# Two sends moved behind a subtraction in GpSimd's order of work

## The chip, the cores and the metric

The kernel runs on one core of a Trainium2 chip. Its engines work from queues of their own, in order, and meet only at semaphores: TensorE (matmuls, PE in the profile), VectorE (DVE), ScalarE (ACT), GpSimd (POOL) and SyncE (SP), which here only issues DMA transfers. The metric is the device time of one execution in microseconds (us), as the median of several runs.

## The reference, cut to what matters

For `x` of 16 batch rows with 256 tokens of width 128 it computes a decoder layer in three steps, each a layer norm, a function and an addition to `x`:

```python
x = x + self_attention(layernorm(x))            # 16 heads of width 8, softmax over 256 keys
x = x + cross_attention(layernorm(x), ctx, mask)  # 16 heads of width 64, 64 masked context keys
x = x + experts(layernorm(x))                   # 8 experts, width 512, gelu; the best 2 of each token
```

`experts` weights the two chosen experts of a token by a softmax over their two router values. All is float32.

## The kernel before, in words

The batch rows go through a pipeline that is written out by hand. Every engine runs the same loop `for j in range(-6, NB + 5)`; one pass of it is called a block here, and named by its `j`. In block `j` several rows are at work in different steps: `l = j + 4` is being projected for the self attention, `a = j + 2` has its attention scores, `bb = j + 1` its second layer norm and its cross scores, `d = j` its cross-attention probabilities and output, and `c = j - 1` its routing. The order of the calls in each engine's loop is the order in that engine's queue. A call for a row outside of 0 to 15 does nothing. So the work thins out at the end: in block 14 there is no row left for the attention scores (`a` would be 16), in block 15 none for the cross scores.

The experts' part works on tiles of 256 token slots, each for one expert. `scatter(c)` (line 1580) writes the normalized tokens of a row, by indirect DMA from GpSimd, into DRAM, sorted by expert. SyncE loads a tile and its weights. For each tile TensorE turns it (`turn_s`, L601), ScalarE copies the high part (`keep_s`, L900), VectorE computes the low part (`split_s`, L1357), TensorE multiplies by the first weights (`up`, L349 to L351), ScalarE applies gelu (L910), TensorE multiplies by the second weights (`down`, L648 and L650), and ScalarE copies the result (`keep_y`, L919). VectorE computes where each token's result goes (`place_rows`, L1347 and L1350). `send_back` (L1590) then writes the result with two indirect DMAs on GpSimd, one for each 128 tokens. The rows form two groups, of 10 and 6. When the first group is sorted, 21 of its tiles run beside the attention of the last rows: 3 tiles in block 11, 4 in blocks 12 and 13, and 5 in blocks 14 and 15. They are `t[0]` to `t[4]` of a block. The other tiles come after the loop.

For the softmax of the cross attention VectorE adds the mask and takes the maxima of each half of a row (`masked`, L1207 and L1211). GpSimd subtracts them (`sub_max(d + 1, m)`, L1537, m = 0 or 1), ScalarE takes the exponential (`exp_b`, L885), VectorE sums (`sum_p`, L1218) and inverts the sums, and in the next block GpSimd multiplies (`weigh_p`, L1545). The other steps of GpSimd's loop: `weigh_experts(c)` (L1552 to L1560, five tiny instructions for the two weights of a token's experts), `split_rest(l)` (L1488 and L1490, parts of the projections), `root_a` and `root_b` (the roots of the three layer norms; `root_b(d, 1)`, L1497 to L1505, is that of the third one), `mask_keep`, `add_bo` (L1521) and `rest_a` (L1513, the low part of the cross attention's keys).

In a block's beginning ScalarE's queue holds, in this order: `keep_s(t[0])`, `apply_x3(d - 1)` (the third normalization, L776, which waits for `root_b`), `keep_s(t[1])`, `keep_attn_t`, `keep_x3t`, `keep_s(t[2])`, the gelu of `t[0]`. The last entries of the block before are `exp_b(d + 1, 0)`, the attention's exponentials (L848), `keep_y(t[4])` and `exp_b(d + 1, 1)`. TensorE's queue holds in a block's beginning the turning of `t[0]` and `t[1]`, `up(t[0])`, `turn_x3`, the turning of `t[2]`, `up(t[1])`, the turning of `t[3]`, `route`, `up(t[2])`, `down(t[0])` and `rank(c)`, which waits for VectorE's `choose(c)`. TensorE's small results take turns in two buffers of PSUM (`small0`, `small1`), and a buffer is free when its reader is done.

`Waits.wait_ge` leaves out a wait for a count that the engine has waited for already. The changed function is `gpsimd_program`.

Of the kernel before, what the change touches and what calls it, by code (L numbers as in the profile page):

```python
# [144 lines left out]
def program(nc, stack, x, ctx_t, mask, attn_w, xq, xk, xv, xo, xbias, bo, w_router, w1, w2, b2, out):  # L145
# [131 lines left out]
    def inside(b):  # L277
        return 0 <= b < NB
# [28 lines left out]
    def tile_at(j, k):  # L307

        before_it = sum(BESIDE.get(i, 0) for i in range(j))
        return before_it + k if k < BESIDE.get(j, 0) else None  # L310
# [1140 lines left out]
    def gpsimd_program(eng):  # L1451
# [17 lines left out]
        def root_a(b):  # L1469
            if not inside(b):  # L1470
                return
            po.wait_ge("const_v", 6)
            po.wait_ge("moments_a", 2 * b + 2)
            po.wait_ge("xn", b)
            eng.tensor_tensor(rstd_a[:, :], moments_a[:, :, 1], eps_col[:, :], ALU.add).then_inc(sem["rstd_a"], 1)
            eng.tensor_tensor(shift_a[:, :], moments_a[:, :, 0], minus_one[:, :], ALU.mult).then_inc(sem["rstd_a"], 1)
            po.wait_ge("rstd_a", 4 * b + 1)
            eng.tensor_tensor(rstd_a[:, :], rstd_a[:, :], minus_half[:, :], ALU.pow).then_inc(sem["rstd_a"], 1)
            po.wait_ge("rstd_a", 4 * b + 3)
            eng.tensor_tensor(shift_a[:, :], shift_a[:, :], rstd_a[:, :], ALU.mult).then_inc(sem["rstd_a"], 1)  # L1480

        def split_rest(b):
            if not inside(b):
                return
            part = [parts[:, k, :, :].rearrange("p c s -> p (c s)") for k in range(NPIECE)]
            po.wait_ge("parts_out", 96 * b)
            po.wait_ge("rest", b + 1)
            eng.tensor_copy(part[1], rest[:, :]).then_inc(sem["part1"], 1)  # L1488
            po.wait_ge("part1", b + 1)
            eng.tensor_tensor(part[2], rest[:, :], part[1], ALU.subtract).then_inc(sem["part2"], 1)  # L1490

        def root_b(b, k):
            if not inside(b):
                return
            po.wait_ge(f"moments_{k + 2}", 2 * b + 2)
            po.wait_ge(f"xn{k + 2}", b)
            eng.tensor_tensor(rstd_b[:, k, :], moments_b[:, k, :, 1], eps_col[:, :], ALU.add).then_inc(  # L1497
                sem[f"rstd_{k + 2}"], 1)
            eng.tensor_tensor(shift_b[:, k, :], moments_b[:, k, :, 0], minus_one[:, :], ALU.mult).then_inc(
                sem[f"rstd_{k + 2}"], 1)  # L1500
            po.wait_ge(f"rstd_{k + 2}", 4 * b + 1)
            eng.tensor_tensor(rstd_b[:, k, :], rstd_b[:, k, :], minus_half[:, :], ALU.pow).then_inc(
                sem[f"rstd_{k + 2}"], 1)
            po.wait_ge(f"rstd_{k + 2}", 4 * b + 3)
            eng.tensor_tensor(shift_b[:, k, :], shift_b[:, k, :], rstd_b[:, k, :], ALU.mult).then_inc(  # L1505
                sem[f"rstd_{k + 2}"], 1)

        def rest_a(b):
            if not inside(b):
                return  # L1510
            po.wait_ge("xs_ps", 2 * b)
            po.wait_ge("a_hi", b + 1)
            eng.tensor_tensor(a_lo[:, :], a_b, f32(a_hi[:, :]), ALU.subtract).then_inc(sem["a_lo"], 1)  # L1513
# [19 lines left out]
        def sub_max(b, m):  # L1533
            if not inside(b):
                return
            po.wait_ge("max_b", 2 * b + m + 1)
            eng.tensor_tensor(s_b[:, m, :, :], s_b[:, m, :, :],  # L1537
                              max_b[:, m, :].unsqueeze(2).to_broadcast([P, NX, T2]), ALU.subtract).then_inc(
                sem["sub_b"], 1)

        def weigh_p(b, m):
            if not inside(b):
                return
            po.wait_ge("rec_step", 2 * b + 2)
            eng.tensor_tensor(s_b[:, m, :, :], s_b[:, m, :, :],  # L1545
                              rec_b[:, m, :].unsqueeze(2).to_broadcast([P, NX, T2]), ALU.mult).then_inc(sem["p_b"], 1)

        def weigh_experts(b):
            if not inside(b):
                return  # L1550
            po.wait_ge("choose_step", 2 * b + 1)
            eng.tensor_tensor(gate[:, 0, :], top_v[:, :, 1], top_v[:, :, 0], ALU.subtract).then_inc(sem["gate_step"], 1)  # L1552
            po.wait_ge("gate_step", 4 * b + 1)
            eng.tensor_tensor(gate[:, 1, :], euler[:, :], gate[:, 0, :], ALU.pow).then_inc(sem["gate_step"], 1)
            po.wait_ge("gate_step", 4 * b + 2)
            eng.tensor_tensor(gate[:, 0, :], gate[:, 1, :], one[:, :], ALU.add).then_inc(sem["gate_step"], 1)
            po.wait_ge("gate_step", 4 * b + 3)
            eng.tensor_tensor(gates[:, b, 0, :], gate[:, 0, :], minus_one[:, :], ALU.pow).then_inc(sem["gate_step"], 1)
            po.wait_ge("gate_step", 4 * b + 4)
            eng.tensor_tensor(gates[:, b, 1, :], gate[:, 1, :], gates[:, b, 0, :], ALU.mult).then_inc(sem["gate_2"], 1)  # L1560

        def name_tokens(b):
            if not inside(b):
                return
            po.wait_ge("const_token", 1)
            po.wait_ge("scatter", 64 * (b - 1))
            eng.tensor_scalar(xn3[b % 2][:, :, D + 1], token_f[:, :], b * S / NT_ALL, None, ALU.add).then_inc(
                sem["token_at"], 1)

        def scatter(b):  # L1570
            if not inside(b):
                return
            po.wait_ge("slot", b + 1)
            po.wait_ge("first", b + 1)
            po.wait_ge("token_at", b + 1)
            po.wait_ge("scatter", 64 * b)
            for m in range(ST):
                for k in range(2):
                    at = 2 * m + k
                    eng.indirect_dma_start(xs_dram[GROUP_OF[b]], bass.IndirectOffsetOnAxis(ap=slots[:, b, at:at + 1], axis=0),  # L1580
                                           xn3[b % 2][:, m, :], None, bounds_check=NE * STRIDE[GROUP_OF[b]] - 1,
                                           oob_is_err=True).then_inc(sem["scatter"], 16)

        def send_back(t):
            if t is None:
                return
            po.wait_ge("place", t + 1)
            po.wait_ge("y", t + 1)
            for m in range(ST):
                eng.indirect_dma_start(y_dram, bass.IndirectOffsetOnAxis(ap=places[t % NL][:, m:m + 1], axis=0),  # L1590
                                       y[t % NW][:, m, :], None, bounds_check=2 * NT_ALL - 1,
                                       oob_is_err=False).then_inc(sem[f"y_out_{t % NW}"], 16)

        def split_w1(e):
            po.wait_ge("w1", 16 * (e + 1))
            po.wait_ge("w1_out", 16 * e)
            eng.tensor_copy(w1_split[:, 0:FF], w1_raw[:, :]).then_inc(sem["w1_split"], 1)
            po.wait_ge("w1_split", 2 * e + 1)
            eng.tensor_tensor(w1_split[:, FF:2 * FF], w1_raw[:, :], f32(w1_split[:, 0:FF]),
                              ALU.subtract).then_inc(sem["w1_split"], 1)  # L1600

        constants()
        for j in range(-6, NB + 5):
            l, a, bb, d, c = j + 4, j + 2, j + 1, j, j - 1
            t = [tile_at(j, k) for k in range(5)]
            for e in SPLIT.get(j, ()):
                split_w1(e)
            rest_a(bb)
            root_b(bb, 0)
            weigh_p(d, 0)  # L1610
            name_tokens(c + 1)
            weigh_p(d, 1)
            scatter(c)
            root_a(l + 1)
            send_back(t[0])
            send_back(t[1])
            sub_max(d + 1, 0)
            weigh_experts(c)
            split_rest(l)
            sub_max(d + 1, 1)  # L1620
            send_back(t[2])
            root_b(d, 1)
            mask_keep(bb + 1)
            send_back(t[3])
            add_bo(bb)
            send_back(t[4])
# [215 lines left out]
    with nc.Block() as block:  # L1842
        block.tensor(tensor_program)
        block.scalar(scalar_program)
        block.vector(vector_program)
        block.gpsimd(gpsimd_program)
        block.sync(sync_program)
# [36 lines left out]
```

## Time and profile before

| | |
|---|---|
| median of 3 runs | 820.2 us (819.3 to 820.4) |
| profiled execution | 821.49 us |
| its span, first to last instruction | 819.6 us |
| mean granted TensorE clock | 0.923 |
| TensorE busy | 704.2 us, 86% |
| VectorE busy | 553.7 us, 68% |
| GpSimd busy | 473.6 us, 58% |
| ScalarE busy | 428.3 us, 52% |

The profile is of one execution, taken by the hardware profiler. Busy time is a share of the span. A line of a timeline has the start and the length in us, the engine, the line of the kernel, the operation, what it writes and reads, and in brackets how long the engine stood idle before it and what released it. An "x2" is several instructions of one form in a row, told as one. Issuing instructions and waits are not counted as busy. The sends are the lines with `DMA_INDIRECT y_dram`: their time on GpSimd is that of preparing the transfer, not that of the transfer itself.

### The profile page before, as it was taken

What the parts mean: (1) busy time and instruction counts of PE and PEld (TensorE: products, weight loads), DVE (VectorE), ACT (ScalarE), POOL (GpSimd) and SP (SyncE); (2) the same over time, 40 slices, a digit from 0 to 9 for tenths busy, and PEclk for the clock granted to TensorE, in tenths of its full rate; (3) what the DMA queues carried; (4) which work ended last, traced back from release to release, by engine and by line L of the source; (5) the groups of instructions that cost most, each with busy time, mean ns of one, the idle gap of its engine ahead of it and who ended that gap; (6) DMA issues with size and microseconds to landing.
All of it is one profiled execution on the core that took longest, in us unless ns stands there. A gap on an engine that the chain in (4) does not pass through costs nothing.

```text
span 819.6 us, 16915 instructions
## 1 busy us (share of the span) xinstructions
PE 704.2 (86%) x5793; PEld 511.2 (62%) x5793; DVE 553.7 (68%) x1253; ACT 428.3 (52%) x798; POOL 473.6 (58%) x616
## 2 busy tenths in 40 slices
PE   3586889999999988988988889999899996999991
PEld 2562537657666565565655657575757775999781
DVE  7563878888888888788888884847444534446643
ACT  1125465665665745646547375656565452655450
POOL 1202245696686877866856656667474776454442
PEclk9686989999999988989889799999998997999996
DMA  4475774848658537255245278543351554567844
GB/s 158 84 202 156 189 174 126 240 123 211 153 189 215 144 82 179 91 115 140 73 90 119 97 240 230 136 144 105 94 179 53 171 187 143 171 198 236 243 137 116
DMA packets 127433, 125.67 MB, mean 153 GB/s; under 512 B 15684, under 2 KB 104668, under 8 KB 127348
## 3 DMA queue, kind: packets, MB, share of 16 engines
q1 hardware_dynamic: 118772, 114.42, 50.8%
q0 software_dynamic: 4992, 8.48, 3.0%
q10 hardware_dynamic: 3584, 1.70, 0.7%
q8 instruction: 46, 0.75, 0.4%
q14 instruction: 39, 0.32, 0.1%
HBM read 77.64 MB, written 48.34 MB: 154 GB/s over the span
## 4 chain that ended last, share of the span: by engine, by line
PE 59%; DVE 19%; ACT 7%; issue 5%; SPq 4%; DMA 4%; ACTq 2%; POOL 1%; DVEq 0%; POOLq 0%
PE small L650 10%; DVE max_a L1134 8%; PE small L581 7%; PE sums L502 7%; PE big L489 4%; PE big L349 4%; PE big L351 4%; PE big L350 4%; PE small L567 4%; PE big L363 3%; PE big L465 2%; ACTq L841 2%; PE small L648 2%; SPq L1773 1%; DVE buffer L1207 1%
## 5 line engine op out<-in xcount | busy, mean ns | idle before, releaser
L1134 DVE TENSOR_REDUCE max_a<-big 128x4 f32<-128x1024 f32 x99 | 117.8, 1218 | 45.5 <-PE big L465 45.4
L848 ACT ACTIVATE probs<-big 128x1024 f32<-128x1024 f32 x112 | 108.7, 1031 | 70.8 <-PE big L489 70.6
L1590 POOL DMA_INDIRECT y_dram<-key_or_y,places x92 | 92.0, 1000 | 70.5 <-ACT key_or_y L919 38.6
L1580 POOL DMA_INDIRECT xs_dram<-xn,slots x64 | 64.9, 1014 | 42.4 <-DVE slots L1293 27.2
L502 PE MATMUL sums<-probs,v_cols 128*32 128x256 f32 x1024 | 85.1, 406 | 0.4 <-ACT probs L848 0.4
L650 PE MATMUL small<-setup_or_hidden 128*128 128x128 f32 x544 | 80.0, 291 | 0.0
L1537 POOL TENSOR_TENSOR buffer<-buffer,max_b 128x1024 f32<-128x1024 f32 x32 | 60.8, 1901 | 29.7 <-DVE max_b L1211 29.7
L1497 POOL TENSOR_TENSOR rstd_b<-moments_b,eps_col 128x2 f32<-128x2 f32 x32 | 6.3, 197 | 111.7 <-DVE moments_b L1178 111.7
L650 PEld LDWEIGHTS small<-setup_or_hidden 128*128 128x128 f32 x544 | 67.0, 194 | 4.7
L581 PE MATMUL small<-buffer 128*128 128x128 f32 x512 | 61.2, 278 | 0.0
L1545 POOL TENSOR_TENSOR buffer<-buffer,rec_b 128x1024 f32<-128x1024 f32 x32 | 60.8, 1900 | 0.1
L581 PEld LDWEIGHTS small<-buffer 128*128 128x128 f32 x512 | 58.4, 192 | 2.9 <-issue 2.9
L465 PE MATMUL big<-k_stack,q_stack 48*128 48x256 bf16 x396 | 40.8, 287 | 11.7 <-DMA k_stack<-parts_dram 8.0
L1236 DVE COPY buffer<-small 128x512 f32<-128x512 f32 x32 | 22.0, 688 | 38.7 <-PE small L567 38.4
L1357 DVE TENSOR_TENSOR fold_gh<-small,fold_gh 128x256 fp32r<-128x256 f32 x46 | 19.3, 420 | 42.4 <-ACT fold_gh L900 42.3
L349 PE MATMUL big<-fold_gh 128*128 128x256 f32 x128 | 41.0, 320 | 8.1 <-DVE fold_gh L1365 5.5
L567 PE MATMUL small<-ident,buffer 128*128 128x128 f32 x256 | 42.3, 303 | 5.8 <-DVE x2t_lo L1197 2.6
L489 PE MATMUL big<-q_stack,k_stack 51*128 51x256 bf16 x448 | 45.4, 283 | 1.7 <-DVE buffer L1087 0.7
L919 ACT ACTIVATE key_or_y<-small 128x256 f32<-128x256 f32 x46 | 17.7, 384 | 55.8 <-PE small L650 55.8
L910 ACT ACTIVATE setup_or_hidden<-big,setup_or_hidden 128x256 f32<-128x256 f32 x96 | 37.6, 478 | 17.3 <-PE big L351 17.2
L489 PEld LDWEIGHTS big<-q_stack,k_stack 51*128 51x128 bf16 x448 | 13.0, 95 | 47.2 <-issue 19.7
L1375 DVE SCALAR_TENSOR_TENSOR fold_w<-buffer,gates,fold_w 128x128 f32<-128x128 f32 x64 | 19.4, 350 | 32.5 <-DMA buffer<-y_dram 31.9
(276 smaller groups left out, 1905.2 us busy)
## 6 DMA issues: line engine op xcount, KB each, us to landing
fold_gh<-w_dram SPq DMA_DIRECT2D x21, 512.0 KB
setup_or_hidden<-w SPq DMA_DIRECT2D x34, 258.0 KB
buffer<-a_all SPq DMA_DIRECT2D x16, 512.0 KB, 5.9
buffer<-u_all SPq DMA_DIRECT2D x16, 512.0 KB, 3.6
u_all<-buffer SPq DMA_DIRECT2D x30, 256.0 KB, 3.6
parts_dram<-parts SPq DMA_DIRECT2D x32, 192.0 KB, 3.7
q_stack<-parts_dram SPq DMA_DIRECT2D x32, 192.0 KB, 4.3
k_stack<-parts_dram SPq DMA_DIRECT2D x32, 192.0 KB, 5.0
```

Source lines behind the costliest of these rows:

```text
L349: eng.matmul(out, w_hi, x_hi, start=start, stop=False)
L489: last = eng.matmul(ps[:, at * S:(at + 1) * S], k_stack[b % 2][rows, (h0 + k) // 2, m * P:(m + 1) * P], q_stack[b % 2][rows, (h0 + k) // 2 ...
L502: last = eng.matmul(sums[32 * k:32 * k + 32, (h0 // 4) * S:(h0 // 4 + 1) * S], v_cols[:, m, h0 + k, :], probs[u % NPROB][:, PLACE[k], :], ...
L567: last = eng.transpose(ps[:, q * P:(q + 1) * P], s_b[:, m, 2 * (q0 + q):2 * (q0 + q) + 2, :].rearrange("p h t -> p (h t)"), ident[:, :])
L581: last = eng.matmul(ps[:, m * P:(m + 1) * P], p_t[:, q, m * P:(m + 1) * P], u_b[:, q, :], start=(q == 0), stop=(q == NPAIR - 1))
L650: last = eng.matmul(ps[:, m * D:(m + 1) * D], hidden[t % 2][:, f, m * P:(m + 1) * P], w2_of(t)[:, f * D:(f + 1) * D], start=False, stop=(f ...
L848: eng.activation(probs[u % NPROB][:, :, :].rearrange("p h s -> p (h s)"), big.at("key", b, u)[:, :], ACT.Exp, scale=SCALE_A).then_inc(sem[ ...
L1134: eng.tensor_reduce(max_a[:, m, h0:h0 + 4].rearrange("p (a half) -> p half a", half=2), big.at("max", b, u)[:, :].rearrange("p (half a t) ...
L1537: eng.tensor_tensor(s_b[:, m, :, :], s_b[:, m, :, :], max_b[:, m, :].unsqueeze(2).to_broadcast([P, NX, T2]), ALU.subtract).then_inc(sem["s ...
L1545: eng.tensor_tensor(s_b[:, m, :, :], s_b[:, m, :, :], rec_b[:, m, :].unsqueeze(2).to_broadcast([P, NX, T2]), ALU.mult).then_inc(sem["p_b"], 1)
L1580: eng.indirect_dma_start(xs_dram[GROUP_OF[b]], bass.IndirectOffsetOnAxis(ap=slots[:, b, at:at + 1], axis=0), xn3[b % 2][:, m, :], None, bo ...
L1590: eng.indirect_dma_start(y_dram, bass.IndirectOffsetOnAxis(ap=places[t % NL][:, m:m + 1], axis=0), y[t % NW][:, m, :], None, bounds_check= ...
```

## The change

In GpSimd's loop the send of a block's first tile moves from before the first subtraction of maxima to behind it, and the send of its second tile moves to behind the experts' weights and the splitting of the rest, just before the second subtraction. Nothing else is changed: the same instructions run, with the same waits, in another order on one engine.

```diff
             weigh_p(d, 1)
             scatter(c)
             root_a(l + 1)
+            sub_max(d + 1, 0)
             send_back(t[0])
-            send_back(t[1])
-            sub_max(d + 1, 0)
             weigh_experts(c)
             split_rest(l)
+            send_back(t[1])
             sub_max(d + 1, 1)
             send_back(t[2])
             root_b(d, 1)
```

## Rows read from the trace of the kernel before

**Rows 1.** The page, part 4: the chain that ended last, share by engine.
```profile
PE 59%; DVE 19%; ACT 7%; issue 5%; SPq 4%; DMA 4%; ACTq 2%; POOL 1%; DVEq 0%; POOLq 0%
```

**Rows 2.** Timeline of GpSimd (start us, us, line, idle before): first subtractions, blocks 11, 14.
```profile
510.68 1.90 POOL L1537 TENSOR_TENSOR buffer<-buffer,max_b 128x1024 f32<-128x1024 f32 x1 [0.74 <-DVE max_b L1211]
...
643.25 1.90 POOL L1537 TENSOR_TENSOR buffer<-buffer,max_b 128x1024 f32<-128x1024 f32 x1 [1.97 <-DVE max_b L1211]
```

**Rows 3.** Timeline of GpSimd, blocks 14 and 15: weights, sends, roots.
```profile
647.22 0.23 POOL L1560 TENSOR_TENSOR gates<-gate,gates 128x2 f32<-128x2 f32 x1
...
649.48 1.04 POOL L1590 DMA_INDIRECT y_dram<-key_or_y,places  x1 [0.18 <-issue]
650.83 0.97 POOL L1590 DMA_INDIRECT y_dram<-key_or_y,places  x1 [0.31 <-issue]
...
652.91 0.20 POOL L1505 TENSOR_TENSOR shift_b<-shift_b,rstd_b 128x2 f32<-128x2 f32 x1
653.68 1.03 POOL L1590 DMA_INDIRECT y_dram<-key_or_y,places  x1 [0.58 <-issue]
```

**Rows 4.** Timeline of GpSimd: the second subtractions of blocks 11 to 14.
```profile
516.60 1.90 POOL L1537 TENSOR_TENSOR buffer<-buffer,max_b 128x1024 f32<-128x1024 f32 x1
...
560.62 1.90 POOL L1537 TENSOR_TENSOR buffer<-buffer,max_b 128x1024 f32<-128x1024 f32 x1 [3.12 <-DVE max_b L1211]
...
604.03 1.90 POOL L1537 TENSOR_TENSOR buffer<-buffer,max_b 128x1024 f32<-128x1024 f32 x1 [0.45 <-DVE max_b L1211]
...
647.40 1.90 POOL L1537 TENSOR_TENSOR buffer<-buffer,max_b 128x1024 f32<-128x1024 f32 x1
```

**Rows 5.** Timeline of ScalarE: the second exponentials of blocks 11 to 14.
```profile
524.40 1.06 ACT L885 ACTIVATE buffer<-buffer 128x1024 f32<-128x1024 f32 x1
...
569.11 1.06 ACT L885 ACTIVATE buffer<-buffer 128x1024 f32<-128x1024 f32 x1
...
612.95 1.06 ACT L885 ACTIVATE buffer<-buffer 128x1024 f32<-128x1024 f32 x1
...
652.41 1.05 ACT L885 ACTIVATE buffer<-buffer 128x1024 f32<-128x1024 f32 x1
```

**Rows 6.** Timeline of TensorE, the first third of block 15.
```profile
654.31 0.39 PE L349 MATMUL big<-fold_gh 128*128 128x256 f32 x1 [1.24 <-DVE fold_gh L1357]
...
658.77 0.44 PE L601 MATMUL small<-ident,fold_gh 128*128 128x128 f32 x2 [0.90 <-DMA b2p<-b_dram]
...
661.02 0.23 PE L648 MATMUL small<-b2p,ones_b 3*128 3x128 bf16 x1
```

**Rows 7.** Timeline of ScalarE, the first third of block 15.
```profile
653.62 0.87 ACT L776 ACTIVATE xn<-fold_w,shift_b,rstd_b 128x128 f32<-128x128 f32 x2
654.39 0.38 ACT L900 ACTIVATE fold_gh<-small 128x256 fp32r<-128x256 f32 x1
...
657.01 1.28 ACT L910 ACT_TABLE_LOAD   x1
658.30 1.58 ACT L910 ACTIVATE setup_or_hidden<-big,setup_or_hidden 128x256 f32<-128x256 f32 x4
659.75 0.40 ACT L900 ACTIVATE fold_gh<-small 128x256 fp32r<-128x256 f32 x1
```

**Rows 8.** Timeline of VectorE, blocks 13 to 15: a split, two placings.
```profile
571.84 0.93 DVE L1347 SCALAR_TENSOR_TENSOR place_f<-fold_gh,expert_f 128x2 f32<-128x2 f32 x1
...
625.77 1.97 DVE L1347 SCALAR_TENSOR_TENSOR place_f<-fold_gh,expert_f 128x2 f32<-128x2 f32 x1
...
654.87 0.42 DVE L1357 TENSOR_TENSOR fold_gh<-small,fold_gh 128x256 fp32r<-128x256 f32 x1 [0.16 <-ACT fold_gh L900]
```

**Rows 9.** One line's instructions (L1347): duration ns shortest, median, longest.
```profile
L1347 DVE SCALAR_TENSOR_TENSOR place_f<-fold_gh,expert_f x34: 211/216/1973, 484.8 to 794.2; 128x2 f32<-128x2 f32 x34
```

**Rows 10.** Windows (stretch, busy us of each engine, granted clock): blocks 13 to 14.
```profile
612.00:616.00 4.00, 1.92 (x13) 1.26 (x13) 1.49 (x6) 2.95 (x5) 3.90 (x3) 0.91 0.10 33
616.00:620.00 4.00, 3.95 (x17) 3.55 (x18) 2.15 (x6) 0.96 (x4) 0.10 (x1) 0.50 0.00 0
```

## The prediction

> **What bounds the kernel now.** I read the chain of waits first. TensorE and VectorE hold 78% of it and GpSimd 1% [rows 1], so a moved GpSimd instruction matters only through what it makes another engine late for. The move acts in blocks 11 to 15, the only ones with tiles beside the attention, and in blocks 11 to 14 alone is there a subtraction of maxima to be moved past (block 15 would subtract for a seventeenth batch row). The second view is therefore GpSimd's timeline in blocks 11 to 14. At each of the four first subtractions GpSimd sits idle, 0.74 us in block 11, most (1.97 us) in block 14, until VectorE's maxima come; the sends in front are finished by then [rows 2]. So the sends are not what holds the first subtraction, and its start does not come forward. They fill time in which GpSimd had nothing else to do. Third, I read the users of the second subtraction (the second exponential on ScalarE) and of the roots behind it, and fourth TensorE's timeline at the block boundaries, where those users stand in order.
>
> **The change part by part.**
>
> *Removed in front of the first subtraction: four sends (two tiles) per block.* Gain: nothing, as GpSimd then waits that much longer for the maxima. Bounds: 0 to 0, because the maxima depend on no send.
>
> *The sends put behind it.* A pair that follows a long instruction takes 2.50 us (647.40 + 1.90 = 649.30 to 650.83 + 0.97 = 651.80), and one that follows a tiny one 2.90 us, since 0.58 us stand idle before it and not 0.18 [rows 3, 4]. The weights of the experts take 2.30 us (643.25 + 1.90 = 645.15 to 647.45) [rows 2, 3]. The second subtraction of a block is thus put off by at most the two pairs, 5.0 to 5.4 us; where it waited for its own maxima, 3.12 us in block 12 and 0.45 in block 13 [rows 4], by less.
>
> *Who waits for it.* The second exponential. From the old end of the second subtraction to that exponential there are 5.9 us in block 11 (518.50 to 524.40), 6.6 in block 12, 7.0 in block 13, and only 3.1 in block 14 (649.30 to 652.41) [rows 4, 5]: there the attention scores of a further row are missing, and ScalarE comes to it early. So blocks 11 to 13 hide the delay behind ScalarE's and TensorE's other work, and block 14 does not.
>
> *Block 14, step by step.* First subtraction ends 645.15, as now. First pair: 647.65. Weights: 649.95. Second pair, behind a tiny instruction: 652.85. Second subtraction: 654.75, where it now ends at 649.30. The exponential starts at 654.8 for 652.41, +2.4 us. ScalarE runs in order: the first copy of block 15's first tile stands behind it, VectorE's split behind that, and the first `up` of block 15 moves from 654.31 to 656.7 [rows 5, 6].
>
> *The roots behind it.* Third pair 657.25; the four root instructions took 651.80 to 653.11, so they end at 658.56 and not 653.11 [rows 3]. The third normalization on ScalarE started 0.5 us after the roots, at 653.62 [rows 7]; it now starts at 658.6, +5.0. Everything behind it on ScalarE waits in line. The second tile's copy goes from 654.39 to 659.4 [rows 7]; VectorE's split starts 0.5 us behind the copy and takes 0.42, so ends at 660.3 [rows 8]; the turning of the third tile needs that result's buffer, 0.4 us: 660.7 [rows 6]; its copy 0.4: 661.1; the table load 1.28: 662.4; the first gelu at 662.4 and not 658.30, +4.1; and the fourth tile's copy 1.45 us later, 663.85 for 659.75 [rows 7]. That copy and its split (0.5 + 0.42) release the first `down`, at 664.8 and not 661.02 [rows 6]. TensorE's own waits before it (1.24 and 0.90 us [rows 6]) are within this, since I follow ScalarE's line and not a sum. **Term: +3.75 us.**
>
> *A neighbour on GpSimd.* The weighting of block 15 was free to start when the last send ended; the whole queue behind the second subtraction moves by 5.4 us. VectorE's placing of the fourth tile now falls at about 664.8, which is where the weighting begins (658.56, plus two pairs and a bias addition, is 664.7). How the two engines disturb each other is seen twice: the placing took 0.93 us in block 13, while the rest of the keys was being computed on GpSimd, and 1.97 us in block 14, under the weighting [rows 8], where it else takes 0.21 to 0.22 [rows 9]. The choice of experts and so TensorE's ranking stand behind the placing. Bounds: 0 to +1.9 us (one weighting). I take +0.6: the placing outlasted by a whole weighting ends at 666.6, and the choice then comes 0.6 us after the first `down`.
>
> The Trainium skill ("SBUF — State Buffer", Who interferes with whom) says that a VectorE instruction with two SBUF inputs and a GpSimd instruction that reads SBUF exclude each other for the whole instruction, and that generating descriptors does not exclude such a VectorE instruction. The placing has two such inputs, and the two long cases agree. By that rule a send running where the keys' rest ran costs the placing nothing; with both long cases gone the third term below would be -2.5 us for -0.3, and the whole +1.85. That is the third rival below, with the chance given there.
>
> *Blocks 11 to 13.* The same shift moves the keys' rest (behind the sends in the queue) by up to 5.4 us into the next block's start, so that it meets other VectorE work. Block 13's placing would lie under the sends: -0.7 us (0.93 to 0.21). At the two other boundaries a split of the maxima or a placing can come under it or out from under it, at most 1.8 us either way (1.97 less 0.21 [rows 8]). I take -0.3 in all: half of block 13's case, as the other two may go against it.
>
> *Queues moved past.* Block 11's splitting of the rest now comes one pair (2.5 us) later, and with it SP's stores of the parts and loads of the stacks, used only in the next block; a block is 44 us long (516.60 to 560.62 [rows 4]). SP's load of the keys waits for the keys' rest: up to 5.4 us later, for a copy near the end of the following block. The landings of the sends come 2.5 to 5.4 us later; the buffers are wanted again four tiles on. All hidden, zero.
>
> **Sum.** 3.75 + 0.6 - 0.3 = +4.05, say +4.1 us. The profiled execution: span 819.6 and 1.9 around it, 821.5 in all; so 825.6 there. The median of the runs is 820.2, 1.3 below it; **824.3 us** for the new median. Behind the first `down` of block 15 the ranking, the turning of probabilities, the last routing and the table of the second group hang on each other, so I see nothing that gives it back.
>
> **The rivals.**
> 1. *The delay is swallowed.* The order of ScalarE is refilled in block 15: TensorE had 1.24 and 0.90 us of waiting [rows 6], and if the landing of weights or another step decides there, the 5 us vanish. For it: GpSimd has 1% of the chain. Against: the roots already end only 0.5 us before their user. Time: 820.2.
> 2. *The clock falls as well.* In block 13, after a stretch with TensorE busy 1.92 of 4 us, the granted clock goes from 0.91 to 0.50, from 2.4 to 1.2 GHz, for the next [rows 10]. Block 15's start would have TensorE waiting some 4 us more. Four busy us at the lower level lose 2 us: 826.3; with the placing at its upper end 827.6. Against: the tile work hidden by ScalarE absorbs part of it.
> 3. *Faster: the placings are freed.* In blocks 13 and 14 the placing no longer meets a long GpSimd instruction, -0.7 and -1.8 us (1.97 to 0.21) [rows 8], as both lie on VectorE ahead of TensorE's next step. It decides if block 14's exponential is not late, that is if the sends cost less than the 3.1 us of room. Then 820.2 - 2.5 = 817.7. For it: the two rows. Against: the pairs' lengths are measured, and 5.4 is over 3.1.
>
> **How the numbers follow.** The forecast 0.60 (its own range 822.4 to 826.5, from the bounds 0 and +1.9 of the placing and about 1 us either way from blocks 11 to 13), rival 1 0.15, rival 2 0.17, rival 3 0.08. A measurement can tell about 0.2%, 1.64 us, from no change. Slower: forecast and clock, 0.77; same 0.15; faster 0.08. The range reaches from 820.0 (into rival 1) to 827.8 (the clock with the placing).
>
> **What would show it.** In the changed profile: first subtractions at the same distance from their maxima, with GpSimd's idle time before them grown by some 5 us; the second exponential of block 14 waiting some 2.4 us for GpSimd, where it now follows ScalarE's copy of the last tile's result directly; the third normalization of block 15 waiting for L1505 for about 5 us; ScalarE's and TensorE's timelines up to block 14 equal within 1 us. Wrong: if the third normalization does not wait, or if the first `down` of block 15 comes less than 2 us later.

## The result and the profile after

| | before | after |
|---|---|---|
| median (12 runs each, lowest to highest) | 820.42 us (816.98 to 822.61) | 827.21 us (823.92 to 831.00) |
| profiled execution, its span | 821.49, 819.6 us | 826.16, 824.3 us |
| mean granted TensorE clock | 0.923 | 0.923 |
| VectorE busy | 553.7 us | 560.3 us |

The ratio is 1.0083, 95% [1.0061, 1.0105]: 6.8 us slower (5.0 to 8.6). The sign was forecast; the size forecast was +4.1. Two executions with a granted clock far below the others (1065.66 us of the kernel before, at 0.567, and 903.69 us of the second experiment, at 0.718) are left out of all times below.

TensorE's, ScalarE's and GpSimd's busy times agree with those before within 1 us. VectorE's grew by 6.6 us, with the same instructions. That is the first sign of a loss where the prediction had put a gain of 0.3.

The profile's page after, part 4, the chain by engine, for [rows 1]:

```profile
PE 51%; DVE 19%; issue 8%; SPq 7%; ACT 6%; DMA 3%; POOL 2%; ACTq 2%; DVEq 0%; POOLq 0%
```

GpSimd has 2% where it had 1%. The chain from 652 to 668 us shows where a good part of the second one comes from (start us, us, engine, what is written, line):

```profile
651.70 1.93 POOL buffer L1537
...
653.80 0.99 POOL y_dram L1590
...
655.10 0.97 POOL y_dram L1590
656.08 0.22 POOL rstd_b L1497
...
657.18 0.21 POOL shift_b L1505
...
657.87 0.48 ACT xn L776
658.35 0.27 ACT fold_gh L900
...
658.72 0.44 DVE fold_gh L1357
...
659.29 0.66 PE small L601 x2
659.95 0.21 PE sums L349
...
663.60 0.26 PE big L349
663.86 0.12 PE big L350
```

The second subtraction, the third pair of sends, the roots, the third normalization, the second tile's copy and split, and TensorE's turning of the third tile hang on each other in a row, as the prediction told it. The last lines add what it had given to a rival: the second `up` (lines with `sums`) runs in steps of 0.21 us, the third (`big`) in steps of 0.12.

GpSimd's timeline after, the first subtractions of blocks 11 and 14, the second one of block 14 and the roots, for [rows 2 to 4]:

```profile
507.65 1.90 POOL L1537 TENSOR_TENSOR buffer<-buffer,max_b 128x1024 f32<-128x1024 f32 x1 [5.74 <-DVE max_b L1211]
...
642.15 1.90 POOL L1537 TENSOR_TENSOR buffer<-buffer,max_b 128x1024 f32<-128x1024 f32 x1 [7.08 <-DVE max_b L1211]
...
651.70 1.93 POOL L1537 TENSOR_TENSOR buffer<-buffer,max_b 128x1024 f32<-128x1024 f32 x1
...
657.18 0.20 POOL L1505 TENSOR_TENSOR shift_b<-shift_b,rstd_b 128x2 f32<-128x2 f32 x1
```

The idle time before the first subtraction grew from 0.74 to 5.74 us and from 1.97 to 7.08: nothing was brought forward. From the start of the first subtraction to that of the second it is now 9.55 us (651.70 - 642.15), where it was 4.15 (647.40 - 643.25): the two pairs, 5.4 us.

ScalarE's timeline after, block 15's first third, for [rows 5, 7]:

```profile
653.67 1.06 ACT L885 ACTIVATE buffer<-buffer 128x1024 f32<-128x1024 f32 x1 [2.25 <-POOL buffer L1537]
...
657.47 0.88 ACT L776 ACTIVATE xn<-fold_w,shift_b,rstd_b 128x128 f32<-128x128 f32 x2 [2.48 <-POOL shift_b L1505]
658.26 0.36 ACT L900 ACTIVATE fold_gh<-small 128x256 fp32r<-128x256 f32 x1
...
660.47 1.28 ACT L910 ACT_TABLE_LOAD   x1
661.77 1.57 ACT L910 ACTIVATE setup_or_hidden<-big,setup_or_hidden 128x256 f32<-128x256 f32 x4
```

Both waits for GpSimd that the prediction named are there: 2.25 us before the second exponential and another 2.48 before the third normalization. The prediction's sign of the second was a wait of about 5 us; the row has 2.48, because the late exponential stands in front of it on ScalarE and has taken up the rest.

TensorE's timeline after, for [rows 6]:

```profile
655.58 0.39 PE L349 MATMUL big<-fold_gh 128*128 128x256 f32 x1 [3.61 <-DVE fold_gh L1357]
...
659.29 0.66 PE L601 MATMUL small<-ident,fold_gh 128*128 128x128 f32 x2 [0.20 <-DVE fold_gh L1357]
...
665.11 0.23 PE L648 MATMUL small<-b2p,ones_b 3*128 3x128 bf16 x1
```

Windows after (stretch; busy us of PE, PEld, DVE, ACT, POOL; granted clock; DMA share; GB/s):

```profile
652.00:656.00 4.00, 0.42 (x3) 0.42 (x4) 0.87 (x3) 1.33 (x2) 3.53 (x3) 1.00 0.69 203
656.00:660.00 4.00, 2.98 (x17) 2.31 (x16) 1.34 (x3) 1.53 (x4) 3.03 (x7) 0.59 0.63 224
660.00:664.00 4.00, 4.00 (x22) 4.00 (x22) 2.40 (x9) 3.90 (x9) 3.50 (x5) 0.56 0.08 25
```

TensorE is busy 0.42 of 4 us while it waits, and then has a granted clock of 0.59 and 0.56, that is the level of 1.2 GHz for most of two stretches. Before, the granted clock was 1.00 in all three stretches:

```profile
652.00:656.00 4.00, 2.35 (x19) 1.91 (x18) 1.97 (x5) 2.64 (x6) 3.03 (x7) 1.00 0.35 92
656.00:660.00 4.00, 3.10 (x28) 2.90 (x26) 2.21 (x8) 3.64 (x8) 3.51 (x4) 1.00 0.86 316
660.00:664.00 4.00, 4.00 (x41) 3.60 (x40) 1.98 (x12) 1.93 (x7) 3.21 (x3) 1.00 0.03 12
```

The lower level costs the second `up` 12 steps of 0.21 instead of 0.12 us, 1.1 us.

The places of the loss follow from subtracting, for one and the same TensorE instruction, its start in the profile of before from its start in another. A single profile wanders by up to 3 us even where the code is equal: after's leads by 2.9 us already at 130 us, where nothing was changed. So only differences between neighbouring marks count (the second and third profile are of the first two experiments below):

| profile | blocks 11 to 14 (500 to 652 us) | start of block 15 (652 us to its ranking) |
|---|---|---|
| after | +1.9 | +5.2 |
| sends moved in block 14 alone | -3.0 | +5.1 |
| sends moved in the other blocks alone | +1.3 | +0.1 |

By the first column before's own profile is an unlucky one in blocks 13 and 14: its granted clock fell there at 581 and at 615 us. The second profile in the table has before's order in those blocks and is 3.0 us ahead of it.

VectorE's timeline after, blocks 12 to 15, for [rows 8] (L1142 splits the maxima of the self attention):

```profile
527.12 1.03 DVE L1142 TENSOR_SCALAR max_parts<-max_a 128x32 bf16<-128x32 f32 x1
...
533.97 1.85 DVE L1347 SCALAR_TENSOR_TENSOR place_f<-fold_gh,expert_f 128x2 f32<-128x2 f32 x1
...
569.60 0.21 DVE L1347 SCALAR_TENSOR_TENSOR place_f<-fold_gh,expert_f 128x2 f32<-128x2 f32 x1
569.84 2.92 DVE L1350 TENSOR_SCALAR places<-place_f 128x2 uint32<-128x2 f32 x1
...
617.11 3.04 DVE L1347 SCALAR_TENSOR_TENSOR place_f<-fold_gh,expert_f 128x2 f32<-128x2 f32 x1
...
664.06 1.37 DVE L1347 SCALAR_TENSOR_TENSOR place_f<-fold_gh,expert_f 128x2 f32<-128x2 f32 x1
```

GpSimd's timeline after, at the third and the fourth of these:

```profile
569.65 0.75 POOL L1521 TENSOR_TENSOR x_bo<-x,bo_all 128x256 f32<-128x256 f32 x1
570.37 2.36 POOL L1513 TENSOR_TENSOR a_lo<-buffer,a_hi 128x1024 fp32r<-128x1024 f32 x1
```

In block 13 the placing's first instruction runs free, 0.21 us instead of 0.93 [rows 8], as the prediction said. But the second one, L1350, starts under the bias addition and is held through the keys' rest as well: it ends at 572.76, the keys' rest at 572.73. Behind it, in order, stand a row maximum and the split that TensorE needs next. From blocks 12 to 15 the instructions so held (over 0.5 us, where they else take about 0.2) sum to 13.2 us, and to 5.4 before. L1350 waits for a semaphore of VectorE alone, so what was said at the start, that the engines meet only at semaphores, does not hold for VectorE and GpSimd.

### The profile page after: what moved, and what is told of

Read it like the earlier page. It is cut to its first block, busy times and chain, and to the rows that moved or that the text cites. A ratio compares the mean times of both kernels' runs of the same rounds, so it can differ in the third digit from the quotient of the medians.

```text
span 824.3 us, 16915 instructions
## 1 busy us (share of the span) xinstructions
PE 703.7 (85%) x5793; PEld 512.6 (62%) x5793; DVE 560.3 (68%) x1253; ACT 428.4 (52%) x798; POOL 474.6 (58%) x616
## 4 chain that ended last, share of the span: by engine, by line
PE 51%; DVE 19%; issue 8%; SPq 7%; ACT 6%; DMA 3%; POOL 2%; ACTq 2%; DVEq 0%; POOLq 0%
DVE max_a L1134 8%; PE small L581 7%; PE small L650 7%; PE sums L502 6%; PE big L489 4%; PE small L567 3%; PE big L349 3%; PE big L350 3%; PE big L351 3%; PE big L363 3%; PE big L465 2%; ACTq L841 2%; SPq L1773 1%; DVE buffer L1207 1%; PE sums L349 1%
```

## The experiments

Each was timed beside the kernel before on the same chip. The theories in the expectations: A is the prediction's (block 14's delay, and the clock on top of it), B says that the earlier blocks lose too, C that the sends' transfers do it, D that the placings on VectorE do it.

**Block 14 alone, and all but block 14.**

```diff
+            early = j != 14          # the second kernel: j == 14
+            if early:
+                send_back(t[0])
+                send_back(t[1])
             sub_max(d + 1, 0)
-            send_back(t[0])
+            if not early:
+                send_back(t[0])
...
-            send_back(t[1])
+            if not early:
+                send_back(t[1])
             sub_max(d + 1, 1)
```

> The sends are moved in block 14 alone; blocks 11, 12, 13 and 15 keep the old order. Theory A (the order of GpSimd's queue in block 14 makes the second exponential and the roots late): TensorE is level with the kernel before up to block 15's first up, then 5.2 us behind it at block 15's ranking (L637), of which 1.1 to 1.4 by the lower clock; total +5 us. Theory B (VectorE's placings and splits, blocked at other moments in blocks 12 and 13, make most of it): less than 2 us. Theory C (the sends' transfers, landing later, meet the loads of tiles): the third normalization does not wait for L1505, and TensorE waits for a DMA at block 15's third or fourth tile.

> The sends are moved in blocks 11, 12, 13 and 15, and block 14 keeps the old order. Theory A: level with the kernel before at block 15's ranking except for what blocks 12 and 13 add, 0 to +2 us there (in the profile after it was +1.8: +0.7 in block 12, +2.0 in block 13, -0.75 and -0.1 behind it), total 0 to +2. Theory B: +5 us or more in total. In both: VectorE's L1350 or L1142 is blocked for 1 to 3 us at the start of block 12 or 13, beside GpSimd's L1513.

Block 14 alone: 825.94 us, ratio 1.0055 [1.0034, 1.0076], +4.5 us. All but block 14: 825.97 us, 1.0063 [1.0037, 1.0089], +5.2 us. So block 14 does what A says, and its profile has the chain's two waits, on ScalarE:

```profile
652.45 1.06 ACT L885 ACTIVATE buffer<-buffer 128x1024 f32<-128x1024 f32 x1 [2.26 <-POOL buffer L1537]
...
656.25 0.88 ACT L776 ACTIVATE xn<-fold_w,shift_b,rstd_b 128x128 f32<-128x128 f32 x2 [2.47 <-POOL shift_b L1505]
```

But the second kernel missed A's 0 to 2 us: the other blocks lose as much again. At block 15's start its profile has before's wait, 1.24 us [rows 6], so nothing of block 14's delay is in it:

```profile
655.60 0.39 PE L349 MATMUL big<-fold_gh 128*128 128x256 f32 x1 [1.24 <-DVE fold_gh L1357]
```

Its VectorE is held in the same places as after's:

```profile
573.08 2.92 DVE L1350 TENSOR_SCALAR places<-place_f 128x2 uint32<-128x2 f32 x1
...
620.95 3.06 DVE L1347 SCALAR_TENSOR_TENSOR place_f<-fold_gh,expert_f 128x2 f32<-128x2 f32 x1
```

What that does to TensorE, in the profile of all but block 14 and then in that of block 14 alone:

```profile
577.59 0.41 PE L591 MATMUL small<-ident,xn 128*128 128x128 f32 x2 [2.70 <-DVE fold_gh L1357]
```

```profile
576.17 0.41 PE L591 MATMUL small<-ident,xn 128*128 128x128 f32 x2 [0.66 <-DVE fold_gh L1357]
```

The wait for VectorE's split is 2.70 us with the changed order in block 12 and 0.66 with the old one, 2.04 us at one place. Against the profile of block 14 alone the other one loses 2.9 us from 545 to 585 us and 1.3 from 585 to 629. The rest of that kernel's profile is not explained by this: the profiled execution (828.08 us, 2.1 above the median) loses a further 4.7 us against before's between 780 and 800 us, far behind the moved sends, where TensorE waits 1.59 us for a split and the granted clock is then 0.52 and 0.63 in two stretches of 4 us. Whether that belongs to the change no run shows.

**Work without use in the place of the sends (theory C).** In the kernel before, block 14 gets two subtractions of GpSimd's own (read by nobody) at each of the two places, and the sends stay.

```diff
             sub_max(d + 1, 0)
+            idle_work(j)     # j == 14: two tensor_tensor(part[2], rest, part[1], subtract)
             weigh_experts(c)
             split_rest(l)
+            idle_work(j)
             sub_max(d + 1, 1)
```

> The kernel before, with its sends where they were; in block 14 two instructions of about 1.15 us each (their result is not used) stand at each of the two places to which the changed kernel moves a pair of sends. Theory A (time in the queue, whatever takes it): the second exponential of block 14 waits for GpSimd (about 1.9 us), the third normalization by about 4.5 us, and block 15's ranking is 4 to 5 us behind the kernel before. Theory C (the transfers of the sends): no loss, 0 to +1 us, since no send has moved.

823.99 us, 1.0039 [1.0009, 1.0068], +3.2 us (0.7 to 5.6). ScalarE's timeline:

```profile
651.69 1.06 ACT L885 ACTIVATE buffer<-buffer 128x1024 f32<-128x1024 f32 x1 [1.52 <-POOL buffer L1537]
...
655.56 0.88 ACT L776 ACTIVATE xn<-fold_w,shift_b,rstd_b 128x128 f32<-128x128 f32 x2 [2.54 <-POOL shift_b L1505]
```

The same two waits appear with no send moved, and the start of block 15 takes 3.7 us more (4 to 5 expected). So block 14's delay needs no transfer of theory C: GpSimd's time in the queue is enough. The exponential's wait is 1.52 us, not the 2.26 of the sends moved in block 14 alone, and the clock did not fall at block 15's start here, so a smaller loss than that of the sends was to be expected; by time the two, 3.2 and 4.5 us, are equal within their intervals.

**TensorE kept at work through the wait.** The change, with 26 matmuls whose result nobody reads ahead of the first `up` of block 15.

```diff
+            if t == 16:
+                ps = big.take(pe, "up", t)
+                for _ in range(26):
+                    eng.matmul(ps[:, 0:2 * P], wqk_hi[:, 0, :], wqk_hi..., start=True, stop=True)
             pe.wait_ge("xs_lo", t + 1)
```

> The changed kernel, with 26 matmuls more on TensorE (nothing uses their result) in the hole of 3.6 us before the first up of block 15. If the lower clock is a part of the loss (theory A with the clock): the granted clock stays at 1.00 from 656 to 664, the second up takes 1.7 us and not 2.7, and block 15's ranking comes 1.0 to 1.4 us earlier than in the changed kernel, 3.8 to 4.2 us behind the kernel before (against its own lead before block 15); total 1 us less than the changed kernel. If ScalarE's line alone sets it: no gain at the ranking.

829.54 us (6 runs), 1.0119 [1.0090, 1.0149], +9.8 us: a miss, it was to be faster than the change. Its windows:

```profile
656.00:660.00 4.00, 2.35 (x19) 1.95 (x18) 0.93 (x3) 1.52 (x5) 3.04 (x7) 1.00 0.89 308
660.00:664.00 4.00, 3.45 (x26) 3.00 (x27) 3.40 (x9) 3.15 (x7) 3.23 (x4) 1.00 0.16 60
```

Where it acts it did what was expected: the clock stays at 1.00, at 2.4 GHz, and block 15's start costs 4.4 us and not 5.2. So the lower clock is worth about 0.8 to 1.1 us of the change's loss, by one profile each. Why the whole did not follow is open. Its profiled execution, the fastest of the six, loses another 1.5 us between 740 and 800 us, far behind the inserted work, where its clock falls once more and before's does not; the other five were slower still.

**The roots ahead of the third send.** The change, with block 14's roots of the third normalization brought forward by one pair.

```diff
             sub_max(d + 1, 1)
+            if j == 14:
+                root_b(d, 1)
             send_back(t[2])
-            root_b(d, 1)
+            if j != 14:
+                root_b(d, 1)
```

> The changed kernel, with the roots of the third norm (L1497 to L1505) ahead of the third tile's send in block 14 alone. Theory A says that the second exponential and the roots both hold block 15 up, the roots more: the exponential still waits 2.3 us for L1537, the third normalization starts about 2.4 us earlier than in the changed kernel (directly behind the first copy of block 15), and TensorE loses 2.5 to 3.5 us between block 14's last down and block 15's ranking, where the changed kernel loses 5.2. If the exponential alone sets it: 5 us as before. If the roots alone: under 1 us.

829.24 us (6 runs), 1.0102 [1.0076, 1.0129], +8.4 us: it was to be faster than the change, and is not. ScalarE's, VectorE's and GpSimd's timelines (one fence each):

```profile
657.69 1.06 ACT L885 ACTIVATE buffer<-buffer 128x1024 f32<-128x1024 f32 x1 [2.25 <-POOL buffer L1537]
...
658.98 0.88 ACT L776 ACTIVATE xn<-fold_w,shift_b,rstd_b 128x128 f32<-128x128 f32 x2
```

```profile
666.88 2.62 DVE L1347 SCALAR_TENSOR_TENSOR place_f<-fold_gh,expert_f 128x2 f32<-128x2 f32 x1
```

```profile
666.57 0.97 POOL L1590 DMA_INDIRECT y_dram<-key_or_y,places  x1 [0.30 <-issue]
667.55 1.92 POOL L1545 TENSOR_TENSOR buffer<-buffer,rec_b 128x1024 f32<-128x1024 f32 x1
```

The normalization no longer waits for the roots, and up to the first `down` block 15 is only 3.2 us late. Then the weighting, which stands behind the roots and so came forward too, meets the placing of the fourth tile: it is held for 2.62 us, from 666.88 to 669.50, through the last part of a send (up to 667.54) and the weighting behind it (up to 669.47). At the ranking, for which 2.5 to 3.5 us were expected, block 15 is 4.4 us late: a miss. This is the prediction's "neighbour on GpSimd", seen here at +1.3 us. In the change itself the same placing took 1.37 us and was over at 665.43, with the first `down` at 665.11, so it cost next to nothing.

**The placings moved out of the way (theory D).** The four placings of a block go, on VectorE, behind the maxima of the next scores. This is done to the change, to before, and to the change in all blocks but 14.

```diff
-            place_rows(t[0])         # and t[1], t[2], t[3] at their places
...
             max_keep(a + 1, 0)
+            for k in range(4):
+                place_rows(t[k])
```

> The changed kernel, with VectorE's placings of a block's first four tiles moved behind the maxima that follow the split of the second norm's output (a time in which VectorE stands idle for 4 to 5 us). Theory D (in blocks 12 to 14 the moved sends push L1513 under VectorE's L1347 and L1350, which it blocks for 1.9, 2.9 and 3.0 us): those stalls go, L1142's of 1.0 us in block 12 stays; TensorE gains 2 to 4 us over blocks 12 to 14 against the changed kernel, and block 15 still loses 4.5 to 5.2; total +2 to +5 us against the kernel before. If the stalls are off TensorE's path: as the changed kernel, +6 to +8.

> The kernel before, with the same move of VectorE's placings. Theory D: its four stalls (0.98, 0.93, 0.98 and 1.97 us) go, and of them 0.7 us at block 13's start and 0.6 us at block 14's ranking were on TensorE's path: 0 to 2 us faster than the kernel before. If they are off the path: the same within 1 us.

> The sends moved in blocks 11, 12, 13 and 15, block 14 in the old order, and the placings moved as in the run beside it. Theory D: the 5 us that this order of the sends cost alone go to 0 to +2 us against the kernel before, level with the kernel before that has the placings moved within 2 us. If that loss is not made by the blocked placings (the clock falling at other times, the transfers): +4 us or more as without the move.

Before, so edited: 821.25 us, 0.9997 [0.9973, 1.0021], no change: what was held in before's own order cost nothing that these times show. The sends moved in all blocks but 14: 822.03 us, 1.0002 [0.9976, 1.0028], that is +0.2 us (-2.0 to +2.3) instead of +5.2 (3.0 to 7.3) with the placings where they were. The whole change: 825.05 us, 1.0040 [1.0018, 1.0062], +3.3 us (1.5 to 5.1) instead of +6.8; the start of block 15 takes 3.9 us more in its profile, where 4.5 to 5.2 were expected. In the profile of the second of these three VectorE's timeline has

```profile
529.27 1.02 DVE L1142 TENSOR_SCALAR max_parts<-max_a 128x32 bf16<-128x32 f32 x1
...
543.55 0.21 DVE L1347 SCALAR_TENSOR_TENSOR place_f<-fold_gh,expert_f 128x2 f32<-128x2 f32 x1
```

The split of the maxima is still held for its 1.02 us, the placings are not, and TensorE's step in block 13 that had waited 2.70 us follows without a wait:

```profile
573.90 0.38 PE L591 MATMUL small<-ident,xn 128*128 128x128 f32 x2
```

So D is shown by time: what the other blocks lose goes when the placings no longer stand on VectorE beside the GpSimd instructions that the sends have shifted, and the same move alone changes nothing. The profiles agree in direction: from 500 to 652 us the two with the changed order and the placings moved come out at -0.3 and +1.0 us against before's profile, and before with the placings moved at -0.9. With the placings away, 3.3 us of the change are left, which fits block 14's delay, measured alone at 4.5 (2.8 to 6.2). None of the eight beats the kernel before.

## Why the prediction was right and where it was not

**The first subtraction gains nothing.** Right: its idle time took up the sends (5.0 and 5.1 us more).

**Block 14's delay.** Right in each link, within 0.5 us. At the first subtraction after's profile leads before's by 1.1 us (642.15 for 643.25), which is added here: the second exponential starts 1.26 + 1.1 = 2.4 us late (+2.4 forecast), the third normalization 3.85 + 1.1 = 4.95 (+5.0). The first gelu is 3.47 + 1.1 = 4.6 us late (+4.1).

**The first `down`, +3.75 forecast.** It is 4.09 + 1.1 = 5.2 us late. Most of the difference is rival 2: the clock fell as well, 1.1 us by the `up`'s 12 steps, 0.8 us by the filled wait. I had made it a case beside the forecast, at 2 us and a chance of 0.17; it came on top of the forecast, at about half that price. Ahead of the fall TensorE was busy 0.42 of 4 us, as that rival had it.

**The neighbour, +0.6.** The mechanism is real (1.37 us for the placing in the change, 2.62 with the roots earlier, 0.21 when free), but in the change it lay beside the late `down`: about 0.

**Blocks 11 to 13, -0.3: the step that failed.** The measured term is +5.2 us (3.0 to 7.3) by time (the second experiment, in which block 15's start lost 0.1 by its profile), and about +4 by the profiles: measured as in the table, blocks 11 to 14 come out at +2.0 us on the mean of four profiles with the changed order there, and at -2.0 on the mean of the three with the old one, before's own 0 among them. The clock is only a part of that: in the same stretch the four spend 7.6 us at the lower level on the mean and the three 5.7, and 1.9 us more at half speed cost at most 1 of the 4 us. The prediction saw the mechanism, bounded each meeting by 1.8 us either way, and then took the one case that gets better and set the others against each other. Two things were missing. The placing is two instructions, and freeing the first from the keys' rest sets the second, L1350, in front of the bias addition and the keys' rest together (2.92 us); in block 14 it is the first that meets the two (3.04). And two GpSimd instructions in a row held VectorE for both, 2.9 to 3.1 us, more than the longest row of before, 1.97 us [rows 8, 9]. The prediction priced L1347, which has two inputs in SBUF, and the split of the maxima, but never L1350, which has one. The Trainium skill ("SBUF — State Buffer", Who interferes with whom) says that a VectorE instruction with at most one SBUF input does not contend with GpSimd outside the two-port modes, but also that a tensor_scalar can enter such a mode, in which the engine that issues first blocks the other for its whole instruction. The row of 2.92 us agrees with the second half, and so do the 1.03 us of L1142; in which mode they ran no run shows.

**"Equal within 1 us up to block 14."** Wrong for the same reason. The profile hid it: after has a lead of 1.1 us at 652 us, as it had 2.9 at the beginning and lost 1.9 in between.

**The sum.** Block 15's 5.2 and some 4 us from blocks 11 to 14 are more than the 6.8 measured, and so are the two halves by time, 4.5 + 5.2. The intervals overlap; whether a part is given back behind block 15 stays open. The total, 827.21 us, lies inside the stated range (820.0 to 827.8) but above the forecast's own (822.4 to 826.5). That it lies inside is luck in part: the upper end was built from the clock and block 15's placing, and what brought the total near it was the loss in blocks 11 to 13, which the prediction had as a small gain.

**The rivals.** Delay swallowed: no. Clock: yes, in addition. Placings freed: the one of block 13 was (0.21 us beside a send), and the time was lost by its neighbour.

## What to carry to other kernels

Before an instruction is moved on GpSimd, list every VectorE instruction that its queue will then run beside, the short single-input ones too, and price a meeting by the GpSimd instructions that follow each other without a gap, not by one. An engine's idle time in front of a wait is free room, and work taken out of it into a chain costs what it is longer than the slack of the reader at the end of the chain: here 5.4 us of sends against 3.1 us of room at the exponential and 0.5 at the normalization. And where the code is equal, compare two profiles first: a lead that one has there is not part of the change.

## What was not expected of the hardware

- A VectorE tensor_scalar of 128x2 with one input in SBUF, 0.17 us elsewhere, took 2.92 us beside two GpSimd instructions, and 2.92 to 2.94 in three other kernels; one of 128x32 took 1.03 us.
- Beside an indirect DMA of GpSimd alone a placing's first instruction runs free, 0.21 to 0.26 us in over 200 cases of the ten profiles; the one that took 2.62 us began beside a send with the weighting next in GpSimd's queue. Why it was held already by then is open.
- VectorE was not let in between two GpSimd instructions that follow each other: 0.75 + 2.36 us of GpSimd gave 2.92, and 0.75 + 2.40 gave 3.04.
- Not every GpSimd instruction holds a placing: beside the 0.72 us of L1502 (128x2) it ran free in all profiles where the two met, 0.22 us at 531.10 after.
- With equal code TensorE's progress differs by up to some 3 us from one profile to the next: at 130 us, where nothing is changed, four of the profiles lie 2.6 to 3.3 us ahead of before's, and the granted clock falls in other places later on.
